# A second attention that takes two heads per step

**Profiler page.** How to read it: one execution, slowest core, us unless ns; L and a number is a source line. 1 busy time by engine, 2 the same in 40 slices (tenths; PEclk the granted TensorE clock), 3 DMA queues, 4 the chain that set the end, 5 groups by cost and what they waited for, 6 DMA issues and landing times.

```text
span 4909.9 us, 49407 instructions; the slowest of 8 cores (4861.8 to 4909.9 us)
## 1 busy us (share of the span) xinstructions
PE 3427.6 (70%) x10539; PEld 1020.5 (21%) x10539; DVE 1754.5 (36%) x2312; ACT 1706.9 (35%) x2110; POOL 196.7 (4%) x272
## 2 busy tenths in 40 slices
PE   2577777775346666835888788778878647587874
PEld 1122222221112222312111111111111122222321
DVE  4355565656532432242223213222231573501011
ACT  3055555552233211131343343444434233032140
POOL 0000000000000011100000000000000000101100
PEclk9666666667568889967555555555555668899987
DMA  3000000001067233322010110110100107622213
GB/s 85 14 5 5 5 6 5 5 5 20 1 180 236 86 99 103 120 63 58 0 33 11 22 33 1 33 33 0 33 17 12 20 1 219 210 78 95 104 60 129
DMA packets 132279, 275.26 MB, mean 56 GB/s; under 512 B 25731, under 2 KB 60979, under 8 KB 132022
## 3 DMA queue, kind: packets, MB, share of 16 engines
q0 software_dynamic: 62208, 154.22, 11.3%
q10 hardware_dynamic: 45840, 75.51, 4.5%
q1 hardware_dynamic: 23974, 42.38, 2.8%
HBM read 237.02 MB, written 41.94 MB: 57 GB/s over the span
## 4 chain that ended last, share of the span: by engine, by line
PE 49%; DVE 16%; DMA 14%; ACT 10%; issue 9%; DVEq 1%; ACTq 1%; POOLq 0%; SPq 0%; POOL 0%
PE psB L512 13%; PE psA L462 9%; PE ps_up L1033 8%; ACT pbuf L481 5%; PE ps_dn L1056 3%; PE psB L462 3%; PE psB L544 2%; PE ps_dn L1655 2%; DVE rrow L525 2%; DMA w2q_scr<-w2b 2%; DMA w2b<-w2q_scr 2%; DMA al_wf<-wdnt 2%; DMA w2b<-wdnq_scr 2%; DMA wdnq_scr<-w2b 2%; DVE pbuf L485 1%
## 5 line engine op out<-in xcount | busy, mean ns | idle before, releaser
L512 PE MATMUL psB<-pbuf,v_km 128*65 128x512 bf16 (+3 forms) x1664 | 799.8, 572 | 197.8 <-ACT pbuf L481 118.2
L525 DVE RECIPROCAL rrow<-psB 1x512 f32<-1x512 f32 x128 | 427.0, 3344 | 866.8 <-PE psB L512 864.5
L481 ACT ACTIVATE pbuf<-psA,negb 128x1024 bf16<-128x1024 f32 x384 | 426.3, 1114 | 402.6 <-PE psB L512 384.3
L1056 PE MATMUL ps_dn<-w2b,hbuf 128*128 128x512 bf16 x1536 | 399.2, 398 | 131.2 <-ACT w2b L1080 35.9
L462 PE MATMUL psA<-qpair,kpair 64*128 64x512 bf16 x768 | 392.4, 617 | 29.8 <-ACT pbuf L481 26.0
L1033 PE MATMUL ps_up<-xqT,w1b 128*128 128x512 bf16 x1024 | 247.3, 405 | 169.6 <-DVE hscr L1192 91.5
L512 PEld LDWEIGHTS psB<-pbuf,v_km 128*65 128x65 bf16 x1664 | 174.8, 142 | 777.4 <-issue 770.3
L481 ACT ACTIVATE pbuf<-psA,nb 128x1024 bf16<-128x1024 f32 (+7 forms) x288 | 255.4, 895 | 225.4 <-PE psB L512 150.7
L462 PE MATMUL psA<-qh,kh 96*128 96x512 bf16 (+3 forms) x496 | 209.4, 512 | 89.9 <-ACT pbuf L481 52.5
L1033 PE MATMUL ps_up<-xnT,w1b 128*128 128x512 bf16 x1024 | 248.7, 387 | 26.5 <-DVE w1b L1091 19.7
L544 PE MATMUL psB<-rrow,c_ones_f 1*64 1x512 f32 x256 | 202.7, 884 | 88.5 <-DVE scrA L535 77.9
(11 more groups left out here) (258 smaller groups left out, 3415.4 us busy)
## 6 DMA issues: line engine op xcount, KB each, us to landing
w1b<-w1q_scr POOLq DMA_DIRECT2D x24, 1024.0 KB, 6.1
w2b<-w2q_scr POOLq DMA_DIRECT2D x48, 512.0 KB, 4.1
w1b<-wupq_scr POOLq DMA_DIRECT2D x24, 1024.0 KB, 5.8
w2b<-wdnq_scr POOLq DMA_DIRECT2D x48, 512.0 KB, 4.0
al_wf<-wupt ACTq DMA_DIRECT2D x64, 256.0 KB, 2.8
al_wf<-wdnt ACTq DMA_DIRECT2D x64, 256.0 KB, 2.7
xs<-x SPq DMA_DIRECT2D x1, 8192.0 KB
wqf<-w1t SPq DMA_DIRECT2D x8, 1024.0 KB
```

Source lines behind the costliest of these rows:

```text
L481: P.op("scalar", lambda e, sc_ap=sc_ap, pb=pb, kw=kw: e.activation(pb, sc_ap, AF.Exp, **kw), reads=pres, sreads=sr, writes=(pbres,))
L512: q_start=q_start, lastkc=lastkc: e.matmul(psB[:, gq:gq + nn][0:65, :], v_km[:, kc * (H * 65) + h * 65: kc * (H * 65) + h * 65 + 65], pb[: ...
L525: P.op("vector", lambda e, b=b, rr=rr: e.reciprocal(rr[:], psB[64:65, b * 512:(b + 1) * 512]), reads=(bres,), writes=(f"rrow{b % 2}",))
L1056: hx=hx, dnp=dnp: e.matmul(dnp[:, n2 * 512:(n2 + 1) * 512], hbuf[:, hc * 512 + qc * 128: hc * 512 + qc * 128 + 128], w2band[bs][:, hx * D ...
```

**Timings so far.**

| what | value |
|---|---|
| time, median of 3 runs | 4921.12 us (4918.64 to 4923.21) |
| the profiled execution, its slowest core | span 4909.9 us (cores 4861.8 to 4909.9 us) |
| busy, share of the span | TensorE 70%, VectorE 36%, ScalarE 35%, GpSimd 4% |
| mean granted TensorE clock of that core | 0.703 |
| share of the chain that ended last | TensorE 49%, VectorE 16%, DMA 14%, ScalarE 10% |
| busy in 2800 to 3000 us | TensorE 160.74, VectorE 53.10, ScalarE 82.45 us; clock 0.54 |

**Reference program.**

```python
def attn1(query):                    # query = layernorm(x), one sequence per core
    q = split_heads(query @ q_w.T + q_b, 16) / sqrt(64)
    k = split_heads(query @ k_w.T + k_b, 16)
    v = split_heads(query @ v_w.T + v_b, 16)
    attn = softmax(einsum('hqd,hkd->hqk', q, k), axis=-1)
    ctx = einsum('hqk,hkd->hqd', attn, v)
    return merge_heads(ctx) @ out_w.T + out_b

x = x + layernorm(mla_causal_attention(layernorm(x)))        # layer 0
x = x + layernorm(quantised_ffn(layernorm(x)))
x = x + layernorm(attn1(layernorm(x)))                       # layer 1
x = x + layernorm(ternary_ffn_gelu(layernorm(x)))            # weights made ternary by mean(|w|)
```

**Change tried.** The second attention is rewritten. A step is now a block of 512 queries and 128 keys for both heads of a pair: the scores of one head contract rows 0 to 63, those of the other rows 64 to 127, into two banks of `psA`; one exponential takes both. Values keep 65 columns. There are 64 steps for each of 8 pairs, three buffers for exponentials, three banks for results, and one bank (`pbank`) for the projections of the next pair, which are spread over the steps. Bounds come from a matmul by a 128x128 matrix of ones, and the root is taken on GpSimd. Sums of two query blocks are gathered by a DMA, inverted as 128x16, written to DRAM, and read back onto 128 partitions; VectorE multiplies. `alpha` sums on VectorE, every third step, and loads from SyncE's queue. The making of the values alternates between two halves of `psA`.

In the whole program, waits are now found from addresses where an access pattern is given, a wait that an earlier or another wait implies is dropped, TensorE does not wait for itself, and there are 8 and 6 slots instead of 4 for the DMAs of SyncE and GpSimd.

```diff
-        self.NSLOT = 4
+        self.NSLOT = {"LD": 8, "GD": 6, "ST": 4, "AL": 4}
...
+        if sem == "T":
+            need[own] = 0
+        return need
...
+    def _waits(self, eng, need):
+        known = self.known[eng]
+        names = list(self.sem_ix)
+        todo = [(names[i], int(need[i])) for i in np.nonzero(need > known)[0]]
+        clocks = [self.clock[d] for d in todo]
+        out = []
+        for k, d in enumerate(todo):
+            i = self.sem_ix[d[0]]
+            if any(c[i] >= d[1] for j, c in enumerate(clocks)
+                   if j != k and not (j > k and clocks[k][self.sem_ix[todo[j][0]]] >= todo[j][1])):
+                continue
+            out.append(d)
+        for c in clocks:
+            np.maximum(known, c, out=known)
+        return tuple(out)
...
+def emit_pairs(P, n_pairs, steps, qk, softmax, pv, evac, filler):
+    todo = [(j, s) for j in range(n_pairs) for s in range(len(steps))]
+    for n in range(len(todo) + 1):
+        if n < len(todo):
+            j, s = todo[n]
+            qk(n, j, steps[s])
+            softmax(n, j, steps[s])
+        if n >= 1:
+            j1, s1 = todo[n - 1]
+            pv(n - 1, j1, steps[s1])
+            evac(n - 1, j1, steps[s1])
+        if n < len(todo):
+            filler(j, s)
...
     for kc in range(NT):
+        ps = psA[:, (kc % 2) * 1024:(kc % 2) * 1024 + 1024]
...
-        P.group("tensor", fns, reads=("lnT", "vwT"), writes=("psA.s0",))
+        P.group("tensor", fns, reads=("lnT", "vwT"), writes=(ps,))
...
+    pbank = psB[:, 1536:2048]
...
+    def proj_mm(j, c, d0, d1):
+        w, dst, sc, bias = chunk_of(j, c)
+        nq = c % 4
+        P.group("tensor", [lambda e, dc=dc: e.matmul(
+            pbank, w[:, dc * 128:(dc + 1) * 128],
+            lnT[:, dc * S + nq * 512: dc * S + (nq + 1) * 512],
+            start=(dc == 0), stop=(dc == 7)) for dc in range(d0, d1)],
+            reads=(w[:], "lnT"), writes=(pbank,))
+
+    def proj_out(j, c):
+        w, dst, sc, bias = chunk_of(j, c)
+        P.op("vector", lambda e: e.tensor_scalar(
+            dst, pbank, sc, bias, ALU.mult, ALU.add),
+            reads=(pbank,), sreads=("qb8", "kbp"), writes=(dst,))
+        P.op("vector", lambda e: e.tensor_tensor(bsq[:], dst, dst, ALU.mult),
+             reads=(dst,), writes=(bsq[:],))
+
+    def norm_mm(j, c):
+        nm = nmax[j % 2]
+        P.group("tensor", [lambda e: e.matmul(
+            pbank, ones_sq[:], bsq[:], start=True, stop=True)],
+            reads=(bsq[:], ones_sq[:]), writes=(pbank,))
+        P.op("vector", lambda e: e.reduce_max(nm[:, c:c + 1], pbank, axis=AX.X),
+             reads=(pbank,), writes=(nm[:],))
...
+    def qk(n, j, step):
+        qb, kc = step
+        q, k = qpair[j % 2], kpair[j % 2]
+        sl = psA[:, (n % 2) * 1024:(n % 2) * 1024 + 1024]
+        P.group("tensor", [lambda e, hh=hh: e.matmul(
+            sl[:, hh * 512:(hh + 1) * 512],
+            k[hh * 64:hh * 64 + 64, kc * 128:(kc + 1) * 128],
+            q[hh * 64:hh * 64 + 64, qb * 512:(qb + 1) * 512],
+            start=True, stop=True) for hh in range(2)],
...
+    def softmax(n, j, step):
+        sl = psA[:, (n % 2) * 1024:(n % 2) * 1024 + 1024]
+        pb, nb = pbuf[n % 3], negb[j % 2]
+        P.op("scalar", lambda e: e.activation(pb[:], sl, AF.Exp, bias=nb[:]),
...
+    def acc_of(j, qb, hh):
+        a = (2 * (4 * j + qb) + hh) % 3
+        return psB[:, a * 512:(a + 1) * 512]
+
+    PVM = 65
+
+    def pv(n, j, step):
+        qb, kc = step
+        pb = pbuf[n % 3]
+        for hh in range(2):
+            acc = acc_of(j, qb, hh)
+            c0 = kc * VW + (2 * j + hh) * 65
+            P.group("tensor", [lambda e, hh=hh, acc=acc, c0=c0: e.matmul(
+                acc[0:PVM, :], v_km[:, c0:c0 + PVM],
+                pb[:, hh * 512:(hh + 1) * 512],
+                start=(kc == 0), stop=(kc == NT - 1))],
...
+    def evac(n, j, step):
+        qb, kc = step
+        if kc != NT - 1:
+            return
...
+            P.op("vector", lambda e, acc=acc, p0=p0: e.tensor_copy(
+                attn[p0:p0 + 64, cols], acc[0:64, :]),
+                reads=(acc,), writes=(attn[p0:p0 + 64, cols],))
+            P.op("vector", lambda e, acc=acc, r0=r0: e.tensor_copy(
+                dn[r0:r0 + 1, :], acc[64:65, :]),
+                reads=(acc,), writes=(dn[r0:r0 + 1, :],))
+        if qb % 2 == 0:
+            return
...
+        P.op("sync", lambda e: e.dma_start(
+            out=rin[:], in_=dn[0:128:32, :]),
+            reads=(dn[:],), writes=(rin[:],), dma=True)
+        P.op("vector", lambda e: e.reciprocal(rout[:], rin[:]),
+             reads=(rin[:],), writes=(rout[:],))
+        P.op("sync", lambda e: e.dma_start(
+            out=row.rearrange("o (p c) -> (o p) c", p=128), in_=rout[:]),
+            reads=(rout[:],), writes=("rden",), dma=True)
+        for hh in range(2):
+            P.op("sync", lambda e, hh=hh: e.dma_start(
+                out=rbc[hh * 64:(hh + 1) * 64, :],
+                in_=row[:, hh * 1024:(hh + 1) * 1024].broadcast_to([64, 1024])),
+                reads=("rden",), writes=(rbc[hh * 64:(hh + 1) * 64, :],),
+                dma=True)
+        P.op("vector", lambda e: e.tensor_tensor(
+            attn[:, half], attn[:, half], rbc[:], ALU.mult),
+            reads=(attn[:, half], rbc[:]), writes=(attn[:, half],))
+
+    plan = {}
+    for c in range(8):
+        b = 7 * c
+        d0 = 0
+        for i, cnt in enumerate((2, 2, 2, 1, 1)):
+            plan.setdefault(b + 2 + i, []).append(("mm", c, d0, d0 + cnt))
+            d0 += cnt
+        plan[b + 6].append(("out", c))
+        plan.setdefault(b + 8, []).insert(0, ("norm", c))
+    plan.setdefault(59, []).append(("bound",))
+
+    def filler(j, s):
+        if (j * 64 + s) % 3 == 0:
+            hw["alpha"]["chunk"]()
+        if j + 1 == 8:
+            return
+        if s == 0:
+            pair_loads(j + 1)
+        for it in plan.get(s, ()):
...
     pair_loads(0)
...
+    for c in range(8):
+        proj_mm(0, c, 0, 8)
+        proj_out(0, c)
+        norm_mm(0, c)
+    bound(0)
+    steps = [(qb, kc) for qb in range(4) for kc in range(NT)]
+    emit_pairs(P, 8, steps, qk, softmax, pv, evac, filler)
...
+        P.op("vector", lambda e: e.tensor_reduce(
+            A[:, i:i + 1], f[:], axis=AX.X, op=ALU.add,
+            apply_absolute_value=True),
+            reads=(rf,), writes=("alphaA",))
...
+        P.op("sync", lambda e: e.dma_start(out=f[:], in_=src),
+             writes=(rf,), dma=True, dmaq="AL")
```

More of the change, by code:

```diff
@@ L32 @@
         "scalar": "Sc"}
+SPACE_CHUNK = 64
+SB_CHUNKS = 229376 // SPACE_CHUNK
+PS_CHUNKS = 8
 class Prog:
@@ L40, in __init__ @@
         self.sems = {}
+        self.sem_ix = {}
         for name in ("T", "V", "Sc", "G"):
-            self.sems[name] = [self.ctx.enter_context(self.nc.semaphore(name)), 0]
-        self.NSLOT = 4
+            self._sem(name)
+        self.NSLOT = {"LD": 8, "GD": 6, "ST": 4, "AL": 4}
         for q in ("LD", "GD", "ST", "AL"):
-            for i in range(self.NSLOT):
-                n = f"{q}{i}"
-                self.sems[n] = [self.ctx.enter_context(self.nc.semaphore(n)), 0]
+            for i in range(self.NSLOT[q]):
+                self._sem(f"{q}{i}")
+        self.nsem = len(self.sem_ix)
         self.dma_idx = {"LD": 0, "GD": 0, "ST": 0, "AL": 0}
         self.consts = {}
-        self.suppress_same_engine = False
         self._names = {}
@@ L53, in __init__, with _sem @@
         self.readers = {}
+        self.where = {}
+        shp = (self.nsem, 4)
+        self.lw = {"SB": np.zeros(shp + (SB_CHUNKS,), np.int32),
+                   "PS": np.zeros(shp + (PS_CHUNKS,), np.int32)}
+        self.rd = {"SB": np.zeros(shp + (SB_CHUNKS,), np.int32),
+                   "PS": np.zeros(shp + (PS_CHUNKS,), np.int32)}
+        self.known = {e: np.zeros(self.nsem, np.int64) for e in ENGS}
+        self.clock = {}
+    def _sem(self, name):
+        self.sem_ix[name] = len(self.sem_ix)
+        self.sems[name] = [self.ctx.enter_context(self.nc.semaphore(name)), 0]
     def _uniq(self, name):
@@ L58, in _uniq, with _place @@
         return name if n == 0 else f"{name}_{n}"
+    def _place(self, h, space):
+        m = self.nc.lookup_mloc(h)
+        if space == "SB":
+            base = int(m.addr)
+        else:
+            base = int(m.bank) * 2048
+        self.where[h.name] = (space, base)
+        return h
     def sb(self, name, shape, dt, stack=None, side=None):
-        return (stack or self.ctx).enter_context(
+        h = (stack or self.ctx).enter_context(
             self.nc.sbuf_tensor(self._uniq(name), shape, dt, side=side))
+        return self._place(h, "SB")
     def ps(self, name, shape, dt, stack=None):
-        return (stack or self.ctx).enter_context(
+        h = (stack or self.ctx).enter_context(
             self.nc.psum_tensor(self._uniq(name), shape, dt))
+        return self._place(h, "PS")
     def dram_in(self, name, shape, dt):
```

(258 more changed lines are left out.)

82 lines of the change are left out of this document (22 added, 60 removed).

**Forecast.** TensorE was taken to set the pace; 770 us of steps, 50 of first projections and 50 of stalls make 870 against about 1,570, 700 less; with 50 elsewhere, 4921 - 750 = 4170 us, range 4000 to 4430.

**After the run.** The edit saved 5.5% of the run time.

The kernel with the change took 4646.74 us (median of 4 runs, 4639.34 to 4671.21) against 4922.16 us before on the same chip: a ratio of 0.945, 95% interval 0.9423 to 0.9477. It is faster by 275 us; 750 us had been forecast, with 4000 to 4430 us as the range.

The account below looks back on a forecast made before the run.

Parts of the forecast that it names:

- the time of a step: In the second attention's loop: 1.92 us at the lower clock, 1.2 us at the higher, 1.5 us taken; 512 steps about 770 us.
- 50 us for stalls in all: In the new loop: about 50 us for steps where TensorE waits for VectorE, which sits in the sums' transfer chain.
- the 820 us (770 + 50) of the forecast: The second attention's loop: about 770 us for 512 steps at 1.5 us, plus 50 us of TensorE waiting for VectorE.
- denser use of the array: In the new loop: should lift TensorE's clock from the lower level for part of it, giving 1.5 us a step.
- 65 of 128 columns keep the clock low: In the loop: the clock (0.65) with 65 value columns sets the pace; finer record leaves 4580 to 4650 us; no chance given.
- Score matmuls of two heads on the two row halves: In each loop step: the two score matmuls run side by side, 0.48 us at the lower clock instead of 0.96.
- The first pair's projections: Query and key projections of the first pair, added to the time of the loop: about 50 us.
- Dropped waits and more transfer slots outside the attention: Elsewhere in the kernel, fewer waits and more DMA slots may give 50 us more.

**Why the forecast of 4170 us was wrong.**

**The main cause.** The new loop of 512 steps was slowed by a wait that no data asked for. The three buffers of exponentials start 32 bytes past a multiple of 64, and the program that places the waits records reads and writes per 64 bytes, so the end of one buffer counted as the start of the next. So in two steps of three the second value matmul waited for the exponential of the next step, and the scores behind it came late for the exponential after that: TensorE and ScalarE took turns. With the record in units of 32 bytes, and nothing else changed but the waits, the kernel took 4107.38 us instead of 4646.74, and the loop 807 us instead of 1333. With the record left as it was and only those three buffers moved by 32 bytes between paddings, it took 4106.6 us. That move also parts the third buffer from the tile of VectorE's squares behind it, with which it shared a unit; the two were not tried apart.

**The step that failed: the time of a step.** The forecast had TensorE set the pace: 0.48 + 0.99 + 0.45 = 1.92 us of matmuls a step with the clock at its lower level, 1.2 us (then the exponential's) at the higher one, and 1.5 us taken as a value in between; it added 50 us for stalls in all. Each of these has TensorE and ScalarE working side by side. Measured were 2.6 us a step, more than the slowest of the three, and neither engine set the pace: TensorE was busy 68% of the loop, ScalarE 43%. The order of the loop does allow the overlap, and was read rightly; which waits the new record would put into it was not looked at, though the change brings that record with it. Once the wait was gone, the loop took 807 us, near the 820 us (770 + 50) of the forecast, but that is partly luck: if the 111 us that TensorE waited for VectorE are taken as stalls, a step took (807 - 111) / 512 = 1.36 us, an estimate, and not 1.5, and the stalls were about twice the 50 us.

**The clock followed the waits.** It was forecast to rise in part, by denser use of the array. It was 0.54 in the second attention before (2322 to 3835 us), 0.65 in the loop of the change, and 0.89 without the false waits, with the same matmuls. That denser use of the array raised it is not shown; that taking the waits away did is. The stretch before (the clock is the third figure from the end):

```profile
2322.00:3835.00 1513.00, 1234.82 (x2684) 237.51 (x2684) 374.22 (x256) 648.43 (x702) 14.48 (x19) 0.54 0.08 18
```

So the false wait cost twice. TensorE's idle time in the loop fell from 422 us (1335.0 - 912.7) to 191 us (809.0 - 618.5), and its busy time from 913 to 618 us: 232 us of waiting and 294 us of slower matmuls. The Trainium skill, "TensorE: Matmul & The Clock Gate", Part 1, says that the lower level is the default and that activity releases the throttle. The trace agrees in so far as the clock rose when TensorE's pauses went. But the kernel before had 25 us in which TensorE was busy all the time, with 64-row scores, 65-column values and four 1-row matmuls that spread the sums, and the granted clock stayed at 0.50, the lower level of 1.2 GHz.

**Not the columns of the values.** A rival was that 65 of 128 columns keep the clock low. With 128 columns alone the loop's clock was 0.64 and the kernel took 4639.56 us; with the false waits gone as well it took 4099.51 us, against 4107.38 us without the wider values, which can't be told apart.

**What was right.** Score matmuls of two heads on the two row halves run side by side: the pair takes 0.54 to 0.56 us at the lower clock where two in sequence took 0.96, and 0.32 to 0.34 us at the higher one, where two projection matmuls over the whole array take 0.43 in sequence. The Trainium skill, "TensorE: Matmul & The Clock Gate", Part 3, says that matmuls in different row groups overlap; these rows agree. The first pair's projections were put at 50 us and took 56 with their bounds (2191.7 to 2247.6). Dropped waits and more transfer slots outside the attention were put at 50 us; what comes before the second attention's value projections fell by 52 us and what comes behind its loop by 17. The two were changed together, and which of them gave it was not tried. The value projections, which now alternate between two halves of `psA`, gained 25 us; that was not tried alone.

**A term that was too small.** VectorE sits behind three transfers at each normalisation, and the forecast put the stalls that this gives TensorE at 50 us. Without the false wait, TensorE waited 111 us at the three largest waits for VectorE, the longest 10.3 us; with only the buffers moved it waited 95 us for VectorE's squares. In the kernel as changed TensorE's own waits for VectorE look small, 28 us in the loop, but the stall was there too: 25 exponentials waited 90 us for the squares, with which the third buffer shares a unit, the longest 10.6 us, and some 87 us of TensorE's waits for ScalarE stand behind these. So this term was mis-sized with the false wait and without it, and does not explain the difference between the two loops.

**To carry to other kernels.**

When waits are derived from addresses, the unit of the record and the starts of the buffers belong together: buffers that take turns must begin and end on whole units, or the turn that they were made for is undone by the neighbour. Two engines that name each other as what ended their idle time, neither of them full, are a sign of it; go to the order of time and check for one instruction which result it waited for against which it reads. The engine named as what ended a wait may itself have waited for a third one, as ScalarE did for VectorE here. And a wait in a loop of matmuls is to be priced with the clock: here more than half of what it cost, 294 of 526 us, was slower matmuls.

**What the runs showed that was not expected.**

The granted clock of the same matmuls in the same order went from 0.65 to 0.89 when the false waits between them went, and going from 65 to 128 columns did nothing to it (0.65 to 0.64, and 0.89 to 0.91). With all 8 cores at work, the slowest core of each run without the false waits held a clock of 0.89 to 0.92 over its loop of 800 us.
